# Seventeen warm-up products, another order of the first scalars and loads, and the last waits behind the end barrier of a fused FFN kernel

## What was changed

In the head, 17 instead of 20 products on `wz` are run, and VectorE rather than GpSimd zeroes `wz`. The coefficients `zc` take three operations instead of four, and those for batch 0 are interleaved with the independent sums of the scalars (`tb0` gets two halves). On the SyncE queue the load of x0(3) goes away, so the weight block w1[0] and two blocks of W2 come one place earlier; x0(3) goes to the ScalarE queue in place of the natural rows `xn`, which are now loaded by SyncE behind the two W2 blocks. At the end, SyncE's four waits for the final stores stand behind the block's end barrier instead of inside the block.

```diff
--- before.py
+++ after.py
@@ -31,7 +31,7 @@
             ON = early.enter_context(nc.sbuf_tensor("ON", [128, 128], f32))
             DE = early.enter_context(nc.sbuf_tensor("DE", [128, 3, 4, 128], f32))
             SA = early.enter_context(nc.sbuf_tensor("SA", [128, 4, 16], f32))
-            tb0 = early.enter_context(nc.sbuf_tensor("tb0", [128, 4, 16], f32))
+            tb0 = early.enter_context(nc.sbuf_tensor("tb0", [128, 2, 4, 16], f32))
             s0 = early.enter_context(nc.sbuf_tensor("s0", [128, 5, 2, 512], f32))
         W2l = sb("W2l", [128, NK, 512], f32r)
         W2h = sb("W2h", [128, NK, 512], f32r)
@@ -227,7 +227,8 @@
                 return ph[i % 2 if lt else 2 + i % 2]
             return ph[i % 4 if lt else (i + 2) % 4]
 
-        block = ctx.enter_context(nc.Block())
+        program = ExitStack()
+        block = program.enter_context(nc.Block())
 
         @block.sync
         def _(e):
@@ -347,10 +348,10 @@
 
             e.dma_start(PK[:, :], pk).then_inc(d_pk, 16)
             load_x0(1)
-            load_x0(3)
             e.dma_start(flat(UVs[:, 0:2, :]), w1[0]).then_inc(d_raw0, 16)
             load_W2(0, 0)
             load_W2(0, 1)
+            e.dma_start(xr[:, 0:2, :].rearrange("p a q -> p (a q)"), xn).then_inc(d_N, 16)
             for n in (5, 6, 7):
                 load_x0(n)
             keep_W1(2)
@@ -491,8 +492,6 @@
                         load_X(b + 2, 2)
             for t in range(4):
                 store_out(B - 1, 1, t)
-            for t in range(4):
-                e.wait_ge(d_o[t], 16 * 2 * B)
 
         @block.gpsimd
         def _(e):
@@ -539,7 +538,6 @@
                 e.dma_start(xr[:, :, :], bass.AP(b2.tensor, 0, [[0, 128], [0, 4], [1, D]]),
                             accum_op=ALU.add).then_inc(d_xa, 16)
 
-            e.memset(wz[:, :], 0.0).then_inc(s_wz, 1)
             e.memset(ON[:, :], 1.0).then_inc(s_on, 1)
             e.wait_ge(s_on, 1)
             diagonal(2, ON[:, 0:1]).then_inc(s_sel, 1)
@@ -661,7 +659,7 @@
                         mm.then_inc(s_l2L, 1)
 
             e.wait_ge(s_wz, 1)
-            for _ in range(20):
+            for _ in range(17):
                 e.matmul(ph[0][:, 0:256], wz[:, 0:128], wz[:, :], start=True, stop=True)
             raw0().then_inc(s_sten, 1)
             even_row(0)
@@ -779,7 +777,7 @@
             def scaled(b, n):
                 mid = x_at(b, n)[0]
                 if (b, n) == (0, 1):
-                    e.wait_ge(s_zc, 4)
+                    e.wait_ge(s_zc, 3)
                 elif (b, n) == (2, 0):
                     e.wait_ge(s_S3, 1)
                     e.wait_ge(s_yl[4], 1)
@@ -941,11 +939,11 @@
 
             load_x0(0)
             load_x0(2)
-            e.dma_start(xr[:, 0:2, :].rearrange("p a q -> p (a q)"), xn).then_inc(d_N, 16)
+            load_x0(3)
             load_x0(4)
             e.wait_ge(d_pk, 16)
             e.activation(junk[:, :], zt[:, 0, 0:1], ACT.Gelu)
-            e.wait_ge(s_zc, 4)
+            e.wait_ge(s_zc, 3)
             scaled(0, 0)
             scaled(0, 1)
             diagonals(0)
@@ -1149,14 +1147,30 @@
 
         @block.vector
         def _(e):
+            def scalars0():
+                cen, o, tu, tl = XS0[:, 1:5, 1:17], SA[:, :, :], tb0[:, 0, :, :], tb0[:, 1, :, :]
+                e.wait_ge(d_pk, 16)
+                e.tensor_tensor(zc[:, 1, :], zt[:, :, 0], zt[:, :, 1], ALU.add).then_inc(s_zc, 1)
+                e.tensor_scalar(zc[:, 0, :], zt[:, :, 2], -1.0, None, ALU.mult).then_inc(s_zc, 1)
+                e.tensor_tensor(tu, XS0[:, 0:4, 1:17], XS0[:, 2:6, 1:17], ALU.add).then_inc(s_sc, 1)
+                e.wait_ge(s_zc, 1)
+                e.scalar_tensor_tensor(zc[:, 1, :], zc[:, 1, :], -2.0, zt[:, :, 2], ALU.mult, ALU.add).then_inc(s_zc, 1)
+                e.tensor_tensor(tl, XS0[:, 1:5, 0:16], XS0[:, 1:5, 2:18], ALU.add).then_inc(s_sc, 1)
+                e.wait_ge(s_zc, 3)
+                e.tensor_scalar(o, cen, zc[:, 0, 0:1], zc[:, 1, 0:1], ALU.mult, ALU.add).then_inc(s_sc, 1)
+                e.wait_ge(s_sc, 3)
+                e.tensor_tensor(o, o, cen, ALU.mult).then_inc(s_sc, 1)
+                e.wait_ge(s_sc, 4)
+                e.scalar_tensor_tensor(o, tu, zt[:, 0, 0:1], o, ALU.mult, ALU.add).then_inc(s_sc, 1)
+                e.wait_ge(s_sc, 5)
+                e.scalar_tensor_tensor(o, tl, zt[:, 0, 1:2], o, ALU.mult, ALU.add).then_inc(s_sc, 1)
+                e.wait_ge(s_sc, 6)
+                e.tensor_scalar(SC[:, 0, :, :], SA[:, :, 1:16:2], zt[:, 0, 3:4], None, ALU.mult).then_inc(s_scal, 1)
+
             def scalars(b):
                 cen, o, tb = XS[:, 1:5, 2:17:2], SC[:, b % 2, :, :], scr[:, :, :]
                 up, down, left, right = XS[:, 0:4, 2:17:2], XS[:, 2:6, 2:17:2], XS[:, 1:5, 1:16:2], XS[:, 1:5, 3:18:2]
-                if b == 0:
-                    cen, o, tb = XS0[:, 1:5, 1:17], SA[:, :, :], tb0[:, :, :]
-                    up, down, left, right = XS0[:, 0:4, 1:17], XS0[:, 2:6, 1:17], XS0[:, 1:5, 0:16], XS0[:, 1:5, 2:18]
-                else:
-                    e.wait_ge(d_xs, 16 * b)
+                e.wait_ge(d_xs, 16 * b)
                 e.tensor_scalar(o, cen, zc[:, 0, b:b + 1], zc[:, 1, b:b + 1], ALU.mult, ALU.add).then_inc(s_sc, 1)
                 e.tensor_tensor(tb, up, down, ALU.add).then_inc(s_sc, 1)
                 e.wait_ge(s_sc, 6 * b + 1)
@@ -1168,7 +1182,7 @@
                 e.wait_ge(s_sc, 6 * b + 5)
                 e.scalar_tensor_tensor(o, tb, zt[:, b, 1:2], o, ALU.mult, ALU.add).then_inc(s_sc, 1)
                 e.wait_ge(s_sc, 6 * b + 6)
-                e.tensor_scalar(SC[:, b % 2, :, :], o if b else SA[:, :, 1:16:2], zt[:, b, 3:4], None, ALU.mult).then_inc(s_scal, 1)
+                e.tensor_scalar(SC[:, b % 2, :, :], o, zt[:, b, 3:4], None, ALU.mult).then_inc(s_scal, 1)
 
             def sums1():
                 mid, up, down, left, right = x_at(0, 1)
@@ -1347,15 +1361,8 @@
                 e.wait_ge(s_l2L, late(b, h, 7, t))
                 e.tensor_tensor(xr[:, t, :], po[t][:, :], xr[:, t, :], ALU.add).then_inc(s_ev, 1)
 
-            e.wait_ge(d_pk, 16)
-            e.tensor_scalar(zc[:, 0, :], zt[:, :, 2], -1.0, None, ALU.mult).then_inc(s_zc, 1)
-            e.tensor_tensor(zc[:, 1, :], zt[:, :, 0], zt[:, :, 1], ALU.add).then_inc(s_zc, 1)
-            e.wait_ge(s_zc, 2)
-            e.tensor_scalar(zc[:, 1, :], zc[:, 1, :], -2.0, None, ALU.mult).then_inc(s_zc, 1)
-            e.wait_ge(s_zc, 3)
-            e.tensor_tensor(zc[:, 1, :], zc[:, 1, :], zt[:, :, 2], ALU.add).then_inc(s_zc, 1)
-            e.wait_ge(s_zc, 4)
-            scalars(0)
+            e.memset(wz[:, :], 0.0).then_inc(s_wz, 1)
+            scalars0()
             sums1()
             mul(0, 0)
             sums0(2)
@@ -1610,6 +1617,15 @@
             for t in range(4):
                 ev(B - 1, 1, t)
 
+        program.close()
+
+
+        def stored(e):
+            for t in range(4):
+                e.wait_ge(d_o[t], 16 * 2 * B)
+
+        stored(nc.sync)
+
 
 _INS = ["xT", "xs", "x", "xn", "pk", "w1", "w2", "b2"]
```

## What the kernel has to compute

```python
def cond(y, zX, zY, zR):          # y = x: (8, 1024, 512), reflect-padded neighbours
    lap_x = left - 2.0 * y + right
    lap_y = up - 2.0 * y + down
    return zX * lap_x + zY * lap_y + zR * y * (1.0 - y)
def ffn(x, W1, b1, W2, b2, scale):
    lt = x[:, 1:17, :]; even, odd = lt[:, ::2, :], lt[:, 1::2, :]
    m1 = (even[:, :4, :, None] * odd[:, :4, None, :]).reshape(8, 2048, 512)
    m2 = (even[:, 4:, :, None] * odd[:, 4:, None, :]).reshape(8, 512, 2048)
    h = einsum('bsd,hd->bsh', x, W1) + scale * einsum('bsd,bhd->bsh', x, m1) + b1
    h = gelu(h)                   # exact gelu
    return einsum('bsh,oh->bso', h, W2) + scale * einsum('bsh,boh->bso', h, m2) + b2
out = x + ffn(cond(x, zX, zY, zR), ...)
```

## Baseline

| | before |
|---|---|
| time, median of 3 runs (lowest to highest) | 1337.73 us (1337.72 to 1338.11) |
| profiled execution: its time / its span | 1337.8 us / 1335.6 us |
| TensorE (PE) busy | 1330.8 us, 100% of the span |
| VectorE (DVE), ScalarE (ACT), GpSimd (POOL) busy | 77%, 60%, 19% |
| share of PE in the chain that ended last | 99% |
| mean DMA traffic | 190 GB/s |

### Its profile

The page is one execution under the profiler, slowest core; times in us unless marked ns, Lnnn a source line. Parts: engine busy times, 40 slices in busy tenths (PEclk is TensorE's granted clock), DMA queues, the critical chain, the costliest instruction groups (busy, mean ns, idle before and its releaser), DMA issues.

```text
span 1335.6 us, 17133 instructions
## 1 busy us (share of the span) xinstructions
PE 1330.8 (100%) x5904; PEld 1100.7 (82%) x5904; DVE 1034.6 (77%) x1775; ACT 795.1 (60%) x1376; POOL 256.5 (19%) x258
## 2 busy tenths in 40 slices
PE   9999999999999999999999999999999999999998
PEld 7888888888888888888888888888888888888887
DVE  8878799858897688976899668996689957665343
ACT  7644567645775556754677546675467754666442
POOL 1000122301232012320132201331022310232000
PEclk9999999999999999999999999999999999999999
DMA  7764388777777577876768667786767866776661
GB/s 245 194 155 151 80 206 213 202 214 204 185 207 200 184 213 198 208 192 200 206 189 221 181 219 191 194 218 182 222 177 215 209 183 200 162 193 162 173 196 48
DMA packets 140069, 253.51 MB, mean 190 GB/s; under 512 B 13648, under 2 KB 37456, under 8 KB 139984
## 3 DMA queue, kind: packets, MB, share of 16 engines
q1 hardware_dynamic: 121888, 200.91, 46.9%
q0 software_dynamic: 17520, 49.81, 22.2%
q10 hardware_dynamic: 576, 1.72, 0.4%
HBM read 189.34 MB, written 63.05 MB: 189 GB/s over the span
## 4 chain that ended last, share of the span: by engine, by line
PE 99%; DVE 0%; POOL 0%; issue 0%; DVEq 0%; POOLq 0%
PE po L640 17%; PE po L638 17%; PE po L639 17%; PE ph L624 15%; PE ph L626 15%; PE ph L622 15%; PE ph L603 1%; PE ph L632 0%; PE ph L665 0%; PE po L582 0%; PE po L696 0%; DVE xr L1348 0%; PE po L596 0%; PE ph L596 0%; PE po L588 0%; PE po L590 0%
## 5 line engine op out<-in xcount | busy, mean ns | idle before, releaser
L638 PE MATMUL po<-W2h,gh 128*128 128x512 f32 x1020 | 396.8, 389 | 0.0
L639 PE MATMUL po<-W2l,gh 128*128 128x512 f32 x1020 | 396.8, 389 | 0.0
L640 PE MATMUL po<-W2h,gl 128*128 128x512 f32 x1020 | 396.8, 389 | 0.0
L622 PE MATMUL ph<-yh,W1h 128*128 128x512 f32 x896 | 348.5, 389 | 0.0
L624 PE MATMUL ph<-yl,W1h 128*128 128x512 f32 x896 | 348.5, 389 | 0.0
L626 PE MATMUL ph<-yh,W1l 128*128 128x512 f32 x896 | 348.5, 389 | 0.0
L640 PEld LDWEIGHTS po<-W2h,gl 128*128 128x128 f32 x1020 | 191.5, 188 | 39.8
L639 PEld LDWEIGHTS po<-W2l,gh 128*128 128x128 f32 x1020 | 191.4, 188 | 39.8
L638 PEld LDWEIGHTS po<-W2h,gh 128*128 128x128 f32 x1020 | 191.4, 188 | 39.7
L622 PEld LDWEIGHTS ph<-yh,W1h 128*128 128x128 f32 x896 | 168.2, 188 | 35.0
L624 PEld LDWEIGHTS ph<-yl,W1h 128*128 128x128 f32 x896 | 168.2, 188 | 34.9
(11 more groups left out here) (123 smaller groups left out, 1370.9 us busy)
## 6 DMA issues: line engine op xcount, KB each, us to landing
W2s<-in_w_dram SPq DMA_DIRECT2D x124, 256.0 KB, 3.7
R<-in_w_dram POOLq DMA_DIRECT2D x62, 512.0 KB, 7.3
uv_scratch<-UVs SPq DMA_DIRECT2D x112, 256.0 KB, 4.3
UVs<-uv_scratch SPq DMA_DIRECT2D x112, 256.0 KB, 3.8
X<-in_xT_dram SPq DMA_DIRECT2D x56, 390.0 KB, 4.7
xr<-in_x_dram SPq DMA_DIRECT2D x16, 1024.0 KB, 5.5
xr<-in_b_dram POOLq DMA_DIRECT2D x16, 1024.0 KB, 10.7
out_dram<-xr SPq DMA_DIRECT2D x64, 256.0 KB, 2.1
```

The source lines that it names most:

```text
L622: e.matmul(bank[:, :], W1h[:, f, blk, wc], yh[:, q, c, :], start=first and c == 0, stop=False, skip_group_check=not first)
L638: e.matmul(po[t][:, :], gh[:, lt, st], W2h[:, k, :], start=i == 0 and lt == 0, stop=False)
L639: e.matmul(po[t][:, :], gh[:, lt, st], W2l[:, k, :], start=False, stop=False)
L640: return e.matmul(po[t][:, :], gl[:, lt, st], W2h[:, k, :], start=False, stop=i == NI - 1 and lt == 1)
```

## Measured

About level: a run takes 0.16% less time than it did.

| | before | after |
|---|---|---|
| time, median of 22 runs (lowest to highest) | 1337.86 us (1337.57 to 1338.38) | 1335.82 us (1335.36 to 1336.39) |
| ratio, 95% interval | | 0.9984 (0.9979 to 0.9990) |
| profiled execution: its time / its span | 1337.8 / 1335.6 us | 1335.95 / 1334.7 us |
| its time less its span | 2.2 us | 1.25 us |
| products on TensorE | 5,904 | 5,901 |

The kernel became 2.04 us (0.15%) faster. The forecast had 0.9 us, with 1336.0 us as the lower end of its range; the time lies 0.2 us under it.

A forecast was written before the change was run, and what follows sets the result against it. The prediction took TensorE to bound the kernel, busy for 1330.8 of 1335.6 us. About 0.4 us from the head and 0.3 to 0.7 us from the tail made 0.9 us off: 1336.8 us, range 1336.0 to 1337.7.

The forecast's parts named there:

- The head, forecast at 0.4 us: Start of TensorE's real work: three fewer readerless products, with the fold about 0.6 us earlier, give about 0.4 us.
- the weight load: In the head: loading w1[0] earlier removes the fold's 0.40 us wait, so that TensorE need not stand still for the fold.
- the shorter scalar chain: In the head: fewer scalar operations take about 0.25 us from VectorE in front of the fold.
- the stencil started sooner would run partly at the lower clock: First stencil products: those started sooner still run at the lower clock, so of 0.66 us only 0.3 to 0.6 us returns.
- The tail, forecast at 0.3 to 0.7 us: Behind the last eviction: with the waits behind it, the end barrier runs under the last store's flight, saving 0.3 to 0.7 us.
- The part inside the span, the barrier: At the kernel's end: after the last store lands, the barrier costs what is left of the span, about 0.5 us.
- The strongest way to the other side: Head: x0(0) or the diagonal comes late, TensorE pauses, some 4 us run at half speed; about 1341 us, slower chance 0.04.
- Within 0.2%: Whole kernel: the time changes by no more than 0.2% either way, given a chance of 0.92.

## Afterwards

### Why the prediction was wrong

**What bounds the kernel.** That TensorE is busy all the time and only the start of its real work and the stretch behind its last product can move was right. With the final waits moved alone the kernel took 1336.11 us, with the head alone 1337.53 us. Between the two nothing changed: from the first product of the later pipeline to the last four evictions the profiled executions took 1300.94 us before (29.08 to 1330.02) and 1300.95 us after (28.88 to 1329.83).

**The head, forecast at 0.4 us.** Right in size, as far as it can be told. With the whole change the kernel took 0.29 us less than with the tail's part alone. With the head's part alone it took 0.43 us less than before, of which 0.18 us lies behind the span and not in the head. The mechanism is borne out where it names the weight load. With the loads put back in the old order the kernel took 1336.13 us, as with no head change, because the fold of the first weights waits for w1[0] (0.80 us) and TensorE then waits for the fold (0.52 us). Three readerless products less in the old kernel gave nothing (1337.79 against 1337.81 us). Of the 0.25 us credited to the shorter scalar chain nothing is to be seen: with the old chain the kernel took 1335.75 us.

**That the stencil started sooner would run partly at the lower clock.** Right. The page's granted clock reads 1.00 throughout, but the products' pace shows the level: 256 columns of a readerless product take 0.22 us, 1.16 columns per ns, which is the level of 1.2 GHz. The stencil started 0.68 us sooner, after 17 products instead of 20, and its longest product took 1192 ns instead of 887, so that in the profiled execution only 0.19 us was left. When the clock rises differs between executions. Eleven of the profiled kernels have the head of the kernel after; their eight stencil products took from 3.67 to 4.68 us, and their float32 products began between 11.52 and 12.78 us. This is the row of one of the two fastest, the kernel in which all five engines wait for the final stores, to be set against the 4.39 us of the kernel after:

```profile
4.70 3.67 PE L580 MATMUL po<-x,DG 128*128 128x512 f32 x8 [0.25 <-DMA x<-in_xT_dram]
```

The Trainium skill, "TensorE: Matmul & The Clock Gate", section "What's actually happening", says that the same kernel can have differing numbers of slow products from run to run; the traces here agree, with the 3.67 and 4.68 us just given. So the 0.19 us of the one profile is not the head's gain, and this variation is enough for the 1.0 us over which the kernel after spreads.

**The tail, forecast at 0.3 to 0.7 us. This is the step that failed: the term stood in the sum with about 0.5 us and measured more than three times that.** It measured 1.85 us by the medians and 1.65 us from the last evictions on, where the head plays no part, and it is the main cause of the outcome: moving the final waits behind the end barrier is worth four fifths of the 2.04 us. It has two parts.

The part inside the span, the barrier, was forecast at about 0.5 us and measured 0.7 us. The forecast let the last store land 2.1 us after the end of its issue at 1333.0 us; the 2.1 us count from the start of the issue at 1332.7 us, and SyncE saw the store at 1334.8 us. From there to the span's end at 1335.6 us the kernel before took 0.8 us; the kernel after ends 0.1 us behind its last store.

The part beyond the span, 0.9 us, had no term in the forecast. The time of an execution goes on beyond the span by 2.17 us before and by 1.31 us with the tail change alone. Before, all five engines were let go together at the end; after, all are let go 1.4 us before the last store is seen, and only SyncE is then held. With all five held until the store had landed the remainder was 1.77 us, with GpSimd alone held 1.80 us, and with any other one 1.28 to 1.50 us. So 0.5 us is GpSimd's part, which now runs under the store. The other 0.4 us stays open in its cause. The remainder is 1.99 us with the new head and the waits in the block, so the head edits take 0.2 us of it, but only while the long block's barrier stands last; and it is 1.7 to 1.8 us when the barrier of a second, short block stands last or when all five engines are held behind the barrier, so 0.2 to 0.3 us goes with the long block's end. What makes this end dear was not settled.

The Trainium skill, "Runtime: NRT & Kernel Launch", section "The ~15µs preamble/postamble breakdown", lists a wait for all engines and a reset of semaphores on each engine behind the kernel. That each engine has its own work there would fit the five different remainders, but no row here shows it. The page gives 1.5 us for each of these two steps, and the whole remainder measured here is 1.25 to 2.2 us, so not all of that time can lie in it.

**The strongest way to the other side** was that TensorE would pause for x0(0), its clock would rise later, and the kernel would take 1341 us. TensorE did wait for x0(0) for 0.25 us, but the clock was not put off by 4 us of work. With 14 readerless products and a pause of 0.78 us the median stayed at 1335.78 us; one run of 11 took 1338.02 us, which was as bad as it got.

**Range and chances.** "Within 0.2%" held, at 0.15%. The range was drawn around 0.9 us as if both terms were known to a few tenths; the 2 us between the span and the time, which no row shows, should have widened it downward.

### What to carry to other kernels

Put the last wait for stores behind the block's end barrier and on the engine with the shortest remainder, here SyncE: the barrier and what the other engines still cost then run while the store is in flight. Here that was worth 1.65 to 1.85 us. Compare the time of an execution with its span; what lies between is not a constant, and an edit at the end can move it. Measure an edit of the tail from a mark behind the head, such as the start of the last evictions: kernels with the same tail agreed there to 0.03 us, while their times differed by up to 0.8 us. In a head bound by two limits at once, here w1[0] and TensorE's own chain, relieving one alone can show nothing: three readerless products less gave 0.0 us while the fold waited for w1[0], and with the load of w1[0] put back the whole gain of the head was gone.

### What the runs showed of the hardware that was not expected

- What an execution takes behind its span depends on which engine is held to the end: SyncE 1.28, VectorE 1.35, ScalarE 1.39, TensorE 1.50, GpSimd 1.80 us (medians), each steady to 0.15 us.
- With all engines meeting in the long block's barrier at the end, it took 2.17 us with the old head and 1.99 us with the new one; with the barrier of a short block at the end 1.69 to 1.72 us.
- A second block with its barrier took 0.5 us inside the span and gave back 0.27 us behind it; under the flight of a store it cost nothing.
- After its waits inside the long block SyncE took from 1334.9 to 1335.3 us to reach its drain; at the second, short block it reached it about 0.1 us after the waits. It is not leaving the long block as such: without waits in it, SyncE ended the issue of the last store at 1332.85 us and reached the drain at 1332.9 us.
